# Six-layer windowed attention: two 512-column matmul pairs moved in TensorE's order of work

## What was changed

Two places in TensorE's `step` are reordered; no instruction is added or removed, and the lists of the other engines stay as they are. The second chunk of the next step's query and key projection stands behind the first pass of the maxima instead of between the fifth and the sixth turn. The third chunk of the next step's value projection stands behind the spread of the reciprocals instead of ahead of it.

```diff
@@ -878,9 +878,9 @@
                     feed1(bb, n - 1)
                 project(0)
                 turn(n, range(1, 5))
-                project(1)
                 turn(n, range(5, 8))
                 maxima(n, 0)
+                project(1)
                 if with_feed:
                     feed2(n - 1)
                 maxima(n, 1)
@@ -912,9 +912,8 @@
                 denominators(n, 1)
                 for i in range(4, 8):
                     values(n, i)
-                value_chunks(2)
                 spread_reciprocals(n, with_next)
-                value_chunks(3)
+                value_chunks(2, 3)
                 combine(l, n)
```

## The computation

```python
# DEPTH = 6, HEADS = 16, DIM_HEAD = 64, WINDOW = 32
def attn_layer(x, Wqkv, qs, ksc, Wo):
    b, n, _ = x.shape
    qkv = x @ Wqkv
    q, k, v = jnp.split(qkv, 3, -1)
    ...
    q = l2norm(q) * qs
    k = l2norm(k) * ksc
    ...
    q = q * cos * scale + rotate_half(q) * sin * scale
    k = k * cos * inv + rotate_half(k) * sin * inv
    out = local_attention(q, k, v)      # windows of 32, each sees itself and the one before
    out = out.transpose(0, 2, 1, 3).reshape(b, n, INNER)
    return out @ Wo
...
for i in range(DEPTH):
    x = attn_layer(shift_tokens(x), Wqkv[i], q_scale[i], k_scale[i], Wo[i]) + x
    x = ffn_layer(shift_tokens(x), ln_g[i], ln_b[i], W1[i], b1[i], W2[i], b2[i]) + x
```

## The kernel as it stood

| | |
|---|---|
| median of 3 runs | 2412.15 us (2411.99 to 2420.2) |
| the profiled execution: time, span | 2425.41 us, 2423.2 us |
| mean granted TensorE clock | 0.893 of full speed |
| PE busy | 2035.7 us, 84% of the span |
| DVE busy | 1303.5 us, 54% |
| ACT busy | 967.8 us, 40% |
| POOL busy | 430.2 us, 18% |
| shares of the chain that ended last | PE 59%, DVE 18%, issue 10%, ACT 9% |

### Its profile

One profiled execution on the slowest core, in us unless ns is written; L12 is line 12 of the kernel. 1 busy time (PEld: TensorE's weight loads), 2 busy tenths in 40 slices (PEclk: granted clock), 3 DMA queues, 4 the chain that ended last, 5 costly groups with the idle time before them and its releaser, 6 DMA issues.

```text
span 2423.2 us, 60729 instructions
## 1 busy us (share of the span) xinstructions
PE 2035.7 (84%) x25646; PEld 1223.2 (50%) x25646; DVE 1303.5 (54%) x3229; ACT 967.8 (40%) x1580; POOL 430.2 (18%) x134
## 2 busy tenths in 40 slices
PE   4977968599799968653986999899999999999996
PEld 1335744355334434441333666666666666666665
DVE  6553146433433354513446766766766766766673
ACT  0332424211122212220333556555655656655653
POOL 0000000000000000022004433333332342342340
PEclk9898977799889966865898999999999999999998
DMA  7001100000000010021010000000000000000000
GB/s 232 1 1 35 35 0 1 19 27 27 1 1 1 1 35 1 1 79 26 14 46 1 2 29 21 3 29 11 13 28 11 13 28 11 13 28 11 12 2 11
DMA packets 45061, 52.23 MB, mean 22 GB/s; under 512 B 5248, under 2 KB 38992, under 8 KB 43776
## 3 DMA queue, kind: packets, MB, share of 16 engines
q1 hardware_dynamic: 43776, 46.32, 6.3%
q0 software_dynamic: 1024, 2.10, 0.3%
HBM read 44.67 MB, written 3.74 MB: 20 GB/s over the span
## 4 chain that ended last, share of the span: by engine, by line
PE 59%; DVE 18%; issue 10%; ACT 9%; DMA 1%; POOL 1%; SPq 1%; DVEq 0%; POOLq 0%; ACTq 0%
PE mixed L820 5%; PE double L1656 4%; PE single L1446 4%; ACT arena L1153 4%; PE double L710 4%; PE single L678 3%; PE double L1487 3%; PE mixed L846 3%; PE double L727 3%; PE single L1442 3%; PE mixed L1514 3%; PE double L1484 2%; DVE arena L962 2%; PE double L1482 2%; PE double L761 2%
## 5 line engine op out<-in xcount | busy, mean ns | idle before, releaser
L1235 POOL TENSOR_TENSOR arena<-arena 128x2048 f32<-128x2048 f32 x48 | 218.0, 4542 | 614.0 <-DVE arena L958 614.0
L1871 DVE TENSOR_REDUCE mx<-single 128x2 f32<-128x512 f32 (+1 forms) x320 | 208.1, 663 | 192.8 <-PE single L1446 190.2
L2153 ACT ACTIVATE arena<-double 128x1024 f32<-128x1024 f32 (+1 forms) x160 | 148.5, 982 | 314.3 <-PE double L1495 314.3
L678 PE MATMUL single<-arena 128*128 128x512 f32 x384 | 211.2, 633 | 3.6 <-DVE arena L958 2.7
L1248 POOL DMA_INDIRECT slots_in<-arena x16 | 15.5, 972 | 1041.5 <-DVEq L2018 1036.9
L1153 ACT ACTIVATE arena<-double 32x1024 f32<-32x1024 f32 x192 | 194.6, 1014 | 4.6 <-PE double L772 0.8
L957 DVE TENSOR_TENSOR arena<-single,arena 128x512 f32<-128x512 f32 x192 | 132.0, 688 | 102.2 <-ACT arena L1123 99.2
L1239 POOL TENSOR_TENSOR arena<-arena 128x2048 f32<-128x2048 f32 x48 | 172.8, 3622 | 76.6 <-DVEq L969 76.6
L1446 PE MATMUL single<-arena 32*128 32x256 bf16 (+1 forms) x640 | 144.3, 315 | 11.5 <-DVEq L1864 6.2
L820 PE MATMUL mixed<-arena 128*128 128x128 f32 x768 | 113.2, 312 | 39.1 <-DVE arena L995 39.1
L820 PEld LDWEIGHTS mixed<-arena 128*128 128x128 f32 x768 | 106.4, 217 | 60.9 <-issue 57.9
(11 more groups left out here) (289 smaller groups left out, 3591.3 us busy)
## 6 DMA issues: line engine op xcount, KB each, us to landing
arena<-in_w SPq DMA_DIRECT2D x32, 256.0 KB, 3.2
arena<-relb_line SPq DMA_DIRECT2D x2, 3072.0 KB, 21.2
arena<-in_l_wqkv SPq DMA_DIRECT2D x6, 1024.0 KB, 5.0
arena<-in_l_wqkv SPq DMA_DIRECT2D x6, 512.0 KB, 3.5
arena<-in_l_wo SPq DMA_DIRECT2D x6, 512.0 KB, 3.8
arena<-in_w SPq DMA_DIRECT2D x16, 176.0 KB
arena<-in_l_w SPq DMA_DIRECT2D x6, 384.0 KB, 2.9
arena<-in_cb SPq DMA_DIRECT2D x1, 2016.0 KB
```

The source lines that it names most:

```text
L678: mm(bank[k % 2], xsT[:, j * P:j * P + P], wqk[:, 512 * c:512 * c + 512], start=True, stop=True).then_inc(pj_psum, 1)
L1235: gp.tensor_tensor(t1[:, j, :], t1[:, j, :], t2[:, j, :], ALU.add).then_inc(pool_step, 1)
L1871: v.tensor_reduce(mx[:, qt, 2 * hp:2 * hp + 2], bank[i % 2].rearrange("p (h k) -> p h k", h=2)[:, :, seen_keys(p, qt)], AX.X, ALU.max).the ...
```

## Measured

The kernel needs nearly the same time, 0.37% less.

The changed kernel took 2400.44 us in the median of 20 runs, the kernel before 2410.93 us in 20. The ratio is 0.9963 with a 95% interval of 0.9947 to 0.9979: about 9 us faster (5 to 13). One run of each, 2680.0 us before and 2675.2 after, was in a slow state and stays out of the ratio. The other single runs of either kernel spread over some 20 us, 2398 to 2422 before and 2393 to 2415 after, so the change only shows over many runs.

What follows compares the result with a forecast made beforehand. TensorE, ScalarE and VectorE take turns in bounding each of 24 steps of about 46 us. From 2412 us, the projection chunk wins 13 us and the value chunk 0, giving 2399 us, range 2390 to 2414.

Steps and rivals of the forecast that it cites:

- The projection chunk: Turns and maxima: without its 2 matmuls among the turns, the 0.54 us evacuation pause closes and maxima start about 0.7 us earlier.
- The value chunk: End of a step, 1.71 us wait for VectorE's first combine product: spreading earlier only rearranges work ahead of it, 0.
- a pause of 1.07 us a step in the second maxima: Second maxima: PE's 25.7 us wait comes earlier and the chunk fills it; mean 0.55 us, times 23 steps, 13 us.
- as if for its instructions: Second maxima: PE waits for nothing the profile shows; arrival assumed set off as the instructions ahead run, so 0.7 us earlier.
- The other side: Second maxima: pause of fixed length behind a fixed instruction does not shrink; 0.15 to 0.3 us a step lost, 2418 us.

## Afterwards

### Why the prediction was right, with one term missed

The gain of 9 us (ratio 0.9963, 0.9947 to 0.9979) has two causes. The projection chunk (the second chunk of the next step's queries and keys), now between the two passes of the maxima, fills time in which PE waits for its own instructions, 25.7 us before and 13.7 after. The value chunk (the third chunk of the next step's values), now behind the spread, splits PE's wait ahead of the combine, and behind the split wait the clock never fell: 9 of 23 combines ran slow before and none after. How the 9 us divide is known only roughly: with the projection chunk moved alone the ratio was 0.9979 (0.9957 to 1.0002), with the value chunk alone 0.998 (0.9956 to 1.0003). Each alone is just not clear of noise, and together they make what both moves measured.

The time forecast, 2399 us with 2390 to 2414, held the 2400.44 us measured. That 2399 came so close is partly luck: the projection chunk alone gave about 5 us, where 13 were forecast for it, and the value chunk, priced at 0, made up for part of that.

**The projection chunk, forecast: the first maxima start 0.7 us earlier.** Right: 5.60 instead of 6.37 us into the step. Without the chunk among them the turns reach ScalarE in time, and its evacuations run without the pause of 0.54 us.

**The chunk costs 0.86 us and then fills a pause of 1.07 us a step in the second maxima, worth 0.55 us on the mean and 13 us in all.** The mechanism was right, the size about twice too large. The pauses fell from 25.7 to 13.7 us. With the chunk behind both passes they came back (24.2 us) and the kernel took 2413.8 us in its one run, although both passes began as early. The gain at the combine was 0.33 us a step, 8 us, in the profiled execution of the whole change, and the chunk alone was worth 5 us (0 to 10) in the timed runs. What was missed: in the five steps with the pause ahead of the very last matmul it did not shrink (1.66 to 1.73 us before, 1.69 to 1.98 after), and the chunk's own time came on top, so that the hidden block behind the maxima starts 0.65 us later there (12.71 against 12.06 us into the step). (The 0.86 us is the time from the chunk's start to that of the next matmul; its row, 1.02 us, overlaps that one.)

What the pause is for was taken as a guess ("as if for its instructions"), and the traces bear it out. The page of the profile before counts instruction transfers of 16 KB (3.34 MB in 204). All 175 pauses of 0.2 us and more with no releaser in the maxima (L727) and the scores (L761), in the six traces from the first step on, end 1.2 to 1.6 us after the end of one of these transfers; stretches that lie so behind a transfer are only 6% of the time. The pauses come at fixed places: in the kernel before ahead of the last 69, 1, 59 and 118 of 128 matmuls in turn. The trace has 1791, 1537 and 1535 matmuls and weight loads between them, which is 7, 6 and 6 times 256 within one, with 7, 6 and 6 transfers in these stretches. The Trainium skill's page "Runtime: NRT & Kernel Launch", section "Instruction fetch mechanics", says that an engine's sequencer streams its program in blocks of 16 KiB, 256 instructions. The trace agrees with that size.

The same rows say why one step in four is different. Before and after the change a pause in the maxima ends 2.8 to 3.9 us after the instruction 256 places ahead of it starts, so the arrival moves with the instructions ahead, as the forecast had assumed, and work within these 256 instructions costs nothing up to the length of the pause. In three kinds of step the 256 instructions begin in the first pass and hold the moved chunk. In the fourth they begin just at the second pass, behind the chunk, which so delays the arrival instead of filling the wait. That the pause is also up to 0.28 us longer in some of these steps is not explained.

**The value chunk, forecast: worth 0, as it only rearranges work ahead of a wait for VectorE.** The step that failed. As to the order of events it was right: VectorE's product comes no earlier, from the last hidden block to the combine it takes 24.3 us before and after, and PE's idle time at the end of a step is not less (39.1 us before; 14.0 and 27.0 after). But the wait is now in two parts, of 0.67 and 1.15 us, instead of one of 1.71. Behind the single wait the granted clock fell to half for about 3 us in 9 of the first 23 steps, and the combine, which is wholly on the path, took 5.4 to 5.8 us instead of 4.2. Behind the split wait this never happened in three profiled kernels: with both chunks moved, with the value chunk alone, and with the projection chunk behind both passes of the maxima. The combines' busy time fell from 113.2 to 100.8 us. With one wait made longer instead, 2.6 to 2.8 us, 16 of 23 combines were slow and the kernel took 2448.3 us, 35 above before, where the moved chunk itself accounts for some 20. So the number of slow combines follows the length of the single wait:

| what PE did ahead of the combine | slow combines of the first 23 |
|---|---|
| waited 0.67, worked 3.1, waited 1.15 us (three kernels) | none |
| waited 1.6 to 1.7 us at a stretch (kernel before; projection chunk alone) | 9; 6 |
| waited 2.6 to 2.8 us at a stretch | 16 |

Whether the work in the middle keeps the clock up, or only that the last wait is short, no run tells apart.

The Trainium skill's page "TensorE: Matmul & The Clock Gate", Part 1, says that the array's clock is set by how busy PE has been recently, at 1.2 or 2.4 GHz. The trace agrees: the 1 us windows stand at 0.50 or 1.00 wherever no change falls into them, and from the second step to the last but one the drops stand in or behind pauses of 1.5 us and more.

How much this gives in a typical run is less sure than that it happens. Nine drops of about 3 us at half the clock would take about 0.006 off the mean granted clock of an execution (an estimate: 9 times 3 us times 0.5, over 2411 us). In the timed runs that mean was 0.905 before and 0.907 with the value chunk alone, 0.903 with the projection chunk alone and 0.905 with both. So the value chunk goes with about 0.002 more in either pair, a third of the estimate. A typical run of the kernel before probably meets fewer slow combines than its trace, whose clock of 0.893 lies below that of all 23 timed runs.

**The other side, forecast as a pause of fixed length that does not shrink, 2418 us.** It did not come, but the steps with the pause ahead of the very last matmul behave like it, for another reason: there the chunk lies outside the 256 instructions over which PE waits.

The profiled executions lie 20.3 us apart in the stretch of the change. That is more than the 9 us of the timed runs, and the traces with one chunk moved alone, 4.3 and 4.5 us below before, add up to less than half of it. How many clock drops and how long pauses one execution meets differs from run to run. The timed runs decide the size, the traces the place.

### What to carry to other kernels

Where PE must wait for a slower engine, it still matters how its idle time is cut: put some independent work in the middle of the wait rather than ahead of it (three kernels with it had no slow combine), and look at the granted clock of the work behind the wait, not only at the wait itself. A pause with no releaser in a run of many short matmuls may be filled with one long matmul, but only if it stands among the 256 instructions ahead of the pause; look at all steps of a loop, as the pause may move with the step. When the runs of a kernel spread over 20 us, a pair of traces can overstate a change twice over.

### What the runs showed of the hardware

- PE's clock fell from 2.4 to 1.2 GHz behind idle times of only 1.7 us, in some steps and not in others with the same schedule, and never at this place behind 1.15 us. It stayed down for about 3 us each time, and that added 1.2 to 1.6 us to a stretch of 4.2 us; with waits of 2.75 us it twice stayed down for about 7 us, from within the wait on.
- PE stood still 0.2 to 2.3 us with no releaser in runs of 128 matmuls of 64 columns, at places that are multiples of 256 matmuls and weight loads apart in the kernel before (1791, 1537 and 1535 counted). Each of the 175 pauses ended 1.2 to 1.6 us after the end of a 16 KB instruction transfer.
- One matmul pair of 0.86 us, put among the 256 instructions ahead of such a pause, took off between 0.25 us and the whole of it; put ahead of them it took off nothing.
